# Two transformer layers on eight cores: every engine's order of work rewritten, and fewer products of zeros

## The chip, the cores and the metric

The kernel runs on 8 cores of one Trainium2 chip. Each core does the same program on its own 2 of the 16 batch elements; the cores exchange nothing. The metric is the device time of the slowest core in microseconds. Five engines work side by side on a core, each through its own queue in order, and wait for one another through semaphores: TensorE (PE; its weight loads are PEld), VectorE (DVE), ScalarE (ACT), GpSimd (POOL) and SyncE (SP), which issues most transfers.

## The reference

`x` is 16 x 128 tokens x 128 features, `ctx` has the same shape. Two layers follow one another, each with self-attention, cross-attention over `ctx` and a mixture of 8 experts of which each token takes its best 2:

```
layer 0:  x = layernorm(x + mha(x, x, x))            16 heads of 8, biases
          x = layernorm(x + mha(x, ctx, ctx))
          x = layernorm(x + moe(x))                  relu, 128 -> 512 -> 128, biases
layer 1:  h = x + mha(rms(x), rms(x), rms(x), mask)  no biases, masked
          h = h + mha(rms(h), ctx, ctx, mask2)
          out = h + shared_ffn(rms(h)) + moe(rms(h)) silu
mha:      softmax(q k^T / sqrt(8)) v, then the output projection
moe:      all experts are computed; gate weights of the best 2 of 8, 0 for the rest
```

## The kernel before

A core's two batch elements, b = 0 and 1, are two independent chains. Each goes through four attention stages st = 0 to 3 (layer 0 self, layer 0 cross, layer 1 self, layer 1 cross) and through the experts of layer 0 after st = 1 and of layer 1 after st = 3. Each element has its own four PSUM banks: `SC[0]`, `SC[1]` (scores, hidden layers), `OB`, `TB`.

The order of all work is one list written out by hand, `ORDER` (line 91). A piece is a name and numbers: `s1.0.2.1` is element 0, stage 2, part 1. Each engine's block goes through the whole list with `pieces()` and issues the pieces that are its own. So the list sets, for each engine by itself, the sequence in its queue; across engines only semaphores count. The names that matter here:

- TensorE: `kproj` (keys and values projected), `qproj`, `s1` (four products of 512 columns that give scores for row maxima only), `nt` (the maxima transposed), `s2` (four groups of exact transposed scores), `av` (four groups, attention times values), `tk` (back to tokens), `hb` and `op` (output projection), `fm` (the normalised input transposed), `lg` (router logits), `h` and `y` (an expert's first and second product), `gt`, `b2`.
- ScalarE: `ib` (a 16-bit identity for the masks), `kh`, `qh`, `qf` (keys and queries rounded and kept), `sc`, `ex` (exponentials), `ot1`, `at`, `ns`, `le`, `gc`, `hr`.
- VectorE: `va` (values copied), `ab` (the rest of the keys), `ka` and `qa` (keys and queries spread by head), `mx` (row maxima, four per stage), `nm`, `sd`, `ot0`, `nr` (normalise by the sums), `rs` (residual and moments), `yn`, `masks` (both masks of layer 1 turned into addends), `rank`, `gates`, `hs`, `ad`, `j1`, `j2`, `xb`.
- GpSimd: `kc` (the rest of the spread keys), `ql`, `kb` (queries and keys for the exact scores), `x0` (the input plus a bias, needs the transfers of `rows` and `x_tok`), `pw` (power -0.5), `af`.

`s1` of a stage needs `ka`, `kc`, `qa` and `va`. `s2` needs `kb`, `ql`, the transposed maxima (`sc`, `sd`) and free banks. `y` of expert number x needs `hr` or `hs` of x, and the hidden product of x + 2 needs the bank of x to be read.

Products of zeros: `WARM` is a 16-bit tile of zeros. TensorE multiplies it by itself into a bank that nobody reads. There are 6 such products ahead of everything (`WARM_UP`, line 567) and groups of them through `keep_clock(bank, n)` (line 348), called inside three functions:

```python
# scores1, before the first product of a stage
if st == 0 and b == 0: keep_clock(OB[b], 4)
if st < 2:             keep_clock(SC[0][b], 3)   # after a wait for ab
# scores2, before the first product
if st < 2 and u == 0:  keep_clock(SC[1][b], 2)   # after a wait for mx
# feature_major
if i < 2:              keep_clock(TB[b], 3)      # after a wait for an
```

Transfers: SyncE issues all weights at the start in the order of use and never waits before the end; they are through by 47 us.

## Time and profile before

| | us |
|---|---|
| median of 3 runs (lowest to highest) | 161.33 (161.31 to 161.62) |
| the profiled execution | 160.65 |
| its span, slowest core (6) | 158.9 |
| spans of the cores | 155.9 to 158.9 |
| TensorE busy | 145.9 (92%), 1218 instructions |
| TensorE weight loads busy | 120.0 (76%) |
| VectorE busy | 104.5 (66%) |
| ScalarE busy | 76.4 (48%) |
| GpSimd busy | 48.6 (31%) |

A span runs from a core's first to its last instruction. Busy time of TensorE is the union of modelled durations, so 92% is not 92% of its peak. "PEclk" or "clock" is the share of full speed that TensorE's clock was granted; it has two levels, 2.4 and 1.2 GHz, so a number between them is a mean over a stretch. A float32 product appears as two records. In the chain of waits each step is followed back to what released it.

### The profile page before, as it was taken

What the parts mean: (1) busy time and instruction counts of PE and PEld (TensorE: products, weight loads), DVE (VectorE), ACT (ScalarE), POOL (GpSimd) and SP (SyncE); (2) the same over time, 40 slices, a digit from 0 to 9 for tenths busy, and PEclk for the clock granted to TensorE, in tenths of its full rate; (3) what the DMA queues carried; (4) which work ended last, traced back from release to release, by engine and by line L of the source; (5) the groups of instructions that cost most, each with busy time, mean ns of one, the idle gap of its engine ahead of it and who ended that gap; (6) DMA issues with size and microseconds to landing.
All of it is one profiled execution on the core that took longest, in us unless ns stands there. A gap on an engine that the chain in (4) does not pass through costs nothing.

```text
span 158.9 us, 3414 instructions; the slowest of 8 cores (155.9 to 158.9 us)
## 1 busy us (share of the span) xinstructions
PE 145.9 (92%) x1218; PEld 120.0 (76%) x1218; DVE 104.5 (66%) x320; ACT 76.4 (48%) x209; POOL 48.6 (31%) x94
## 2 busy tenths in 40 slices
...
GB/s 141 166 232 268 248 333 239 288 322 308 319 192 5 0 0 0 4 0 0 4 2 0 0 2 4 0 0 4 0 0 0 6 0 0 0 4 0 0 4 33
DMA packets 7088, 12.42 MB, mean 78 GB/s; under 512 B 920, under 2 KB 2080, under 8 KB 7072
## 3 DMA queue, kind: packets, MB, share of 16 engines
...
q8 instruction: 10, 0.16, 0.4%
q10 hardware_dynamic: 288, 0.08, 0.2%
q14 instruction: 6, 0.05, 0.1%
HBM read 12.07 MB, written 0.13 MB: 77 GB/s over the span
## 4 chain that ended last, share of the span: by engine, by line
PE 79%; DVE 12%; issue 3%; DMA 2%; ACT 1%
PE SC L530 20%; PE TB L550 10%; PE OB L550 9%; DVE MX L786 6%; PE SC L468 5%; PE SC L470 4%; PE OB L481 3%; PE TB L378 3%; PE SC L409 3%; PE SC L465 3%; PE SC L363 2%; DMA XF<-x_feat 2%; PE TB L493 2%; PE TB L348 2%; PE SC L348 2%
## 5 line engine op out<-in xcount | busy, mean ns | idle before, releaser
L1087 POOL TENSOR_TENSOR RD<-RE,EXPN 128x1 f32<-128x1 f32 x12 | 6.6, 550 | 61.3 <-DVE RE L857 34.9
L666 ACT ACTIVATE PT<-SC 128x512 f32<-128x512 f32 x32 | 18.7, 597 | 12.8 <-PE SC L470 12.3
L702 ACT ACTIVATE HT<-SC,CV 128x128 f32<-128x128 f32 x64 | 18.1, 368 | 10.7 <-PE SC L530 7.2
L468 PE MATMUL SC<-QA,A 128*128 128x256 f32 x64 | 21.1, 354 | 2.2 <-ACT QB L657 1.0
L786 DVE TENSOR_REDUCE MX<-SC 128x4 f32<-128x512 f32 x24 | 16.1, 686 | 4.1 <-PE SC L409 3.7
L530 PE MATMUL SC<-XT,W1b 128*128 128x128 f32 x144 | 18.2, 276 | 0.1
L530 PEld LDWEIGHTS SC<-XT,W1b 128*128 128x128 f32 x144 | 17.1, 192 | 0.5 <-issue 0.5
L707 ACT ACTIVATE HT<-SC 128x512 f32<-128x512 f32 x18 | 10.5, 597 | 14.3 <-PE TB L550 7.2
L971 DVE SCALAR_TENSOR_TENSOR HT<-HT,SC 128x512 f32<-128x512 f32 x18 | 12.2, 684 | 7.7 <-ACT HT L707 7.5
L530 PE MATMUL SC<-XT,W1a 128*128 128x128 f32 x128 | 16.9, 278 | 0.0
L470 PE MATMUL SC<-QB,KB 128*128 128x256 f32 x64 | 16.6, 283 | 0.0
L468 PEld LDWEIGHTS SC<-QA,A 128*128 128x128 f32 x64 | 12.5, 195 | 4.5 <-issue 2.0
L530 PEld LDWEIGHTS SC<-XT,W1a 128*128 128x128 f32 x128 | 15.4, 192 | 0.6 <-issue 0.2
L1048 POOL TENSOR_SCALAR A<-AB,CV 128x256 fp32r<-128x256 f32 x24 | 11.7, 502 | 10.9 <-DVE AB L753 10.0
L470 PEld LDWEIGHTS SC<-QB,KB 128*128 128x128 f32 x64 | 12.4, 193 | 0.5
L409 PE MATMUL SC<-A,QA 128*128 128x512 f32 x24 | 12.1, 539 | 0.7 <-DVE MX L786 0.3
L780 DVE TENSOR_SCALAR QA<-QH,CV 128x256 fp32r<-128x256 f32 x16 | 9.3, 619 | 3.4 <-ACT QH L646 3.0
L550 PE MATMUL TB<-W2b,HT 128*128 128x128 f32 x80 | 10.6, 277 | 0.0
L550 PEld LDWEIGHTS TB<-W2b,HT 128*128 128x128 f32 x80 | 9.6, 192 | 0.2 <-issue 0.2
L683 ACT ACTIVATE XT<-OB,CV 128x128 f32<-128x128 f32 x10 | 4.0, 405 | 11.3 <-PE OB L511 11.2
L657 ACT ACTIVATE QB<-TB 32x128 fp32r<-32x128 f32 x16 | 4.3, 268 | 10.0 <-PE TB L433 9.5
L988 DVE SCALAR_TENSOR_TENSOR X<-OB,G,X 128x128 f32<-128x128 f32 x16 | 5.5, 349 | 5.4 <-PE OB L550 4.8
...
## 6 DMA issues: line engine op xcount, KB each, us to landing
...
```

The costliest lines, as they stand in the source:

```text
L409: pe.matmul(o[:], QA[b][:, a, j, :], A[b][:, a], start=st < 2, stop=True, skip_group_check=True).then_inc(s1[b], 1)
L468: pe.matmul(half, A[b][:, a, 2 * c2 + cc, :], QA[b][:, a], start=st < 2, stop=False, skip_group_check=True)
L470: i = pe.matmul(half, KB[b][:, a, 2 * c2 + cc, :], QB[b][:, a], start=False, stop=True, skip_group_check=True)
L530: i = pe.matmul(SC[x % 2][b][:, c * S:(c + 1) * S], W1[l][:, e, c * 128:(c + 1) * 128], XT[(1, 4)[l]][b][:], start=True, stop=True)
L550: i = pe.matmul(y_bank(b, x), HT[x % 2][b][:, c, :], W2[l][:, e, c, :], start=c == 0, stop=c == HC - 1, skip_group_check=True)
L666: act.activation(PT[b][:, u, :], s2_bank(b, u)[:], ACT.Exp).then_inc(ex[b], 1)
L702: i = act.activation(HT[x % 2][b][:, c, :], SC[x % 2][b][:, c * S:(c + 1) * S], ACT.Relu, bias=B1[:, e, c:c + 1])
L707: act.activation(HT[x % 2][b][:].rearrange("p c t -> p (c t)"), SC[x % 2][b][:], ACT.Tanh, scale=0.5).then_inc(th[b], 1)
L780: i = dve.tensor_scalar(QA[b][:, :, j, :], QH[b][:], col(QM + j), None, ALU.mult)
L786: dve.tensor_reduce(MX[b][:, a, j, :], s1_bank(b, g)[:].rearrange("p (c k) -> p c k", c=CS), AX.X, ALU.max).then_inc(mx[b], 1)
L971: dve.scalar_tensor_tensor(HT[x % 2][b][:].rearrange("p c t -> p (c t)"), HT[x % 2][b][:].rearrange("p c t -> p (c t)"), 1.0, SC[x % 2][b] ...
L1048: i = pool.tensor_scalar(A[b][:, :, c, :], AB[b][:], col(CM + c), 1.0, ALU.mult, ALU.mult)
```

## The change

`ORDER` is rewritten from its first to its last piece: 27 of the groups' products of zeros leave, and every engine gets a new sequence. The pieces of real work are the same ones (`j1`, `j2` only get a further number). The calls of `keep_clock` leave `scores1`, `scores2` and `feature_major`; they become pieces of their own, `w0` to `w4`, of which the list uses four once each: `w0.0.0`, `w1.0.0`, `w4.0.0`, `w2.0.0`. The core of the diff, with the list's first rows:

```diff
 ORDER = """
-kproj.0.0 qproj.0.0 kh.0.0 qproj.1.0 kproj.1.0 qh.0.0 ab.0.0 qf.0.0 va.0.0 kc.0.0 qa.0.0 qh.1.0
-ka.0.0 qf.1.0 ql.0.0 kh.1.0 s1.0.0.0 s1.0.0.1 mx.0.0.0 s1.0.0.2 mx.0.0.1 s1.0.0.3 kb.0.0 nm.0.0.0
-mx.0.0.2 nt.0.0.0 sc.0.0.0 ib.0 sd.0.0.0 x0.0 mx.0.0.3 s2.0.0.0 nm.0.0.1 ab.1.0 s2.0.0.1 ex.0.0.0
-ka.1.0 kc.1.0 va.1.0 nt.0.0.1 av.0.0.0 sd.0.0.1 sc.0.0.1 kb.1.0 ex.0.0.1 qa.1.0 s2.0.0.2 s2.0.0.3
...
+w0.0.0 kproj.0.0 va.0.0 kproj.1.0 ib.0 va.1.0 qproj.0.0 kh.0.0 qproj.1.0 qh.0.0 ab.0.0 qf.0.0
+qa.0.0 w1.0.0 kc.0.0 qh.1.0 ka.0.0 qf.1.0 ql.0.0 kh.1.0 qa.1.0 s1.0.0.0 s1.0.0.1 mx.0.0.0
+s1.0.0.2 ab.1.0 kb.0.0 w4.0.0 mx.0.0.1 ka.1.0 kc.1.0 w2.0.0 nm.0.0.0 s1.0.0.3 mx.0.0.2 nt.0.0.0
+sc.0.0.0 ql.1.0 sd.0.0.0 s1.1.0.0 mx.0.0.3 s2.0.0.0 s1.1.0.1 mx.1.0.0 ex.0.0.0 s2.0.0.1 nm.0.0.1
...
+            def zeros_first(b):
+                keep_clock(OB[b], 4)
+            def zeros_keys(b, st):
+                pe.wait_ge(ab[b], st + 1)
+                keep_clock(SC[0][b], 3)
+            def zeros_shift(b, st):
+                pe.wait_ge(mx[b], 4 * st + 2)
+                keep_clock(SC[1][b], 2)
+            def zeros_norm(b, st):
+                pe.wait_ge(an[b], st + 1)
+                keep_clock(TB[b], 3)
+            def zeros_other(b):
+                keep_clock(OB[1 - b], 5)
```

Four stretches of the new list that the prediction speaks of: the end of the first attention's preparation on GpSimd is `kc.0.0 ql.0.0 kb.0.0 kc.1.0 ql.1.0 kb.1.0 x0.0` (before: `kc.0.0 ql.0.0 kb.0.0 x0.0 kc.1.0 kb.1.0 ql.1.0`); in the second attention it is `pw.0.0 kc.0.1 af.0.0 pw.1.0 kc.1.1 ql.0.1 kb.0.1 ql.1.1 af.1.0 kb.1.1` (before: `pw.0.0 kc.0.1 af.0.0 kb.0.1 ql.0.1 pw.1.0 af.1.0 kc.1.1 kb.1.1 ql.1.1`). VectorE has `nm.0.1.1 qa.1.1 sd.0.1.1 masks.0 mx.1.1.0 mx.1.1.1 ot0.0.1 mx.1.1.2 nm.1.1.0 mx.1.1.3 nr.0.1` (before, `masks.0` stands behind `gates.0.0`, where the experts have begun). TensorE goes into the experts with `av.1.1.2 fm.0.1 av.1.1.3 lg.0.0 h.0.0.0 tk.1.1 h.0.0.1 hb.1.1 y.0.0.0` (before: `lg.0.0 h.0.0.0 av.1.1.2 av.1.1.3 h.0.0.1 y.0.0.0 gt.0.0 tk.1.1 b2.0.0 h.0.0.2 h.0.0.3 y.0.0.1 hb.1.1`). In the experts the old list often has two `h` and then two `y`, the new one alternates `h` and `y`.

## Rows read from the trace of the kernel before

**Rows 1.** Spans and mean granted clock of three cores.
```profile
core 0: 158.0 us, clock 0.968
core 1: 157.6 us, clock 1.000
...
core 6: 158.9 us, clock 0.989
```

**Rows 2.** Core 6, busy us (x instructions) of each engine in four stretches.
```profile
4.30:47.20 42.90, 38.77 (x300) 26.72 (x300) 30.94 (x82) 22.51 (x61) 24.06 (x42) 1.00 0.94 268
47.20:84.00 36.80, 36.80 (x322) 34.70 (x320) 21.62 (x83) 21.77 (x78) 6.40 (x11) 1.00 0.01 3
84.00:117.90 33.90, 29.05 (x241) 20.58 (x240) 26.03 (x78) 15.68 (x39) 15.68 (x27) 0.95 0.00 1
117.90:156.80 38.90, 38.54 (x356) 37.22 (x356) 25.75 (x78) 14.90 (x30) 0.55 (x2) 1.00 0.01 1
```

**Rows 3.** Line 530, layer 0's first expert products, on cores 6, 1 and 0.
```profile
L530 PE MATMUL SC<-XT,W1a x56: 275/275/377, 47.2 to 59.2; 128*128 128x128 f32 x56
...
L530 PE MATMUL SC<-XT,W1a x56: 275/275/377, 46.0 to 58.1; 128*128 128x128 f32 x56
...
L530 PE MATMUL SC<-XT,W1a x56: 275/275/377, 45.9 to 57.9; 128*128 128x128 f32 x56
```

**Rows 4.** Groups by line, TensorE: products of zeros on SC.
```profile
L348 PE MATMUL SC<-WARM 128*128 128x512 bf16 x20 | 5.6, 380 | 0.0
```

**Rows 5.** The chain of waits, core 6: start us, us, what.
```profile
61.28 0.65 PE TB L348 x3
```

**Rows 6.** Timeline of core 6, TensorE: start us, us, what [idle before <-releaser].
```profile
0.98 2.74 PE L567 MATMUL SC<-WARM 128*128 128x512 bf16 x6 [0.98 <-DVE WARM L738]
4.30 1.19 PE L363 MATMUL SC<-XF,WA 128*128 128x128 f32 x4 [0.58 <-DMA XF<-x_feat]
...
10.65 0.82 PE L409 MATMUL SC<-A,QA 128*128 128x512 f32 x2
...
18.70 0.70 PE L409 MATMUL SC<-A,QA 128*128 128x512 f32 x2 [0.21 <-DVE QA L780]
...
30.23 0.70 PE L409 MATMUL SC<-A,QA 128*128 128x512 f32 x2 [0.18 <-issue]
```

**Rows 7.** Timeline of core 6, VectorE.
```profile
7.47 0.92 DVE L780 TENSOR_SCALAR QA<-QH,CV 128x256 fp32r<-128x256 f32 x2 [0.18 <-ACT QH L646]
...
11.28 1.29 DVE L786 TENSOR_REDUCE MX<-SC 128x4 f32<-128x512 f32 x2 [1.90 <-PE SC L409]
...
16.57 1.87 DVE L780 TENSOR_SCALAR QA<-QH,CV 128x256 fp32r<-128x256 f32 x2
...
21.98 0.26 DVE L836 RECIPROCAL RS<-TB 128x16 f32<-128x16 f32 x1
...
41.28 0.25 DVE L836 RECIPROCAL RS<-TB 128x16 f32<-128x16 f32 x1
...
50.26 0.49 DVE L910 TENSOR_SCALAR MZ<-MI 128x256 f32<-128x256 int32 x2
...
52.44 0.17 DVE L926 TENSOR_TENSOR MF<-MF 128x4 f32<-128x4 f32 x1
```

**Rows 8.** Timeline of core 6, GpSimd.
```profile
13.31 0.45 POOL L1077 TENSOR_TENSOR BS<-RV 128x128 f32<-128x128 f32 x1 [2.21 <-DMA Xin<-x_tok]
...
15.24 1.11 POOL L1048 TENSOR_SCALAR A<-AB,CV 128x256 fp32r<-128x256 f32 x2 [0.25 <-DVE AB L749]
```

**Rows 9.** Timeline of core 6, TensorE, in stage 2 of element 1.
```profile
92.73 0.38 PE L408 MATMUL SC<-MA,IDB 128*128 128x512 bf16 x1 [1.35 <-DVE VA L775]
...
94.92 0.33 PE L511 MATMUL OB<-CV,YN 128*128 128x128 f32 x1 [1.11 <-DVE YN L903]
```

**Rows 10.** Core 0, busy us of each engine, then clock, DMA share, GB/s.
```profile
10.00:12.00 2.00, 1.00 (x3) 0.44 (x4) 1.97 (x4) 0.13 (x1) 1.42 (x2) 0.94 0.92 280
12.00:16.00 4.00, 3.97 (x25) 2.74 (x24) 3.80 (x11) 1.91 (x5) 3.51 (x7) 0.61 0.95 242
```

More of the change, by code:

```diff
@@ new lines @@
+mx.1.0.2 s2.0.0.2 x0.0 nt.1.0.0 ot0.0.0 s2.0.0.3 ex.0.0.2 sd.1.0.0 sc.1.0.0 mx.1.0.3 av.0.0.2
+ex.0.0.3 s2.1.0.0 nm.1.0.1 av.0.0.3 ex.1.0.0 nt.1.0.1 s2.1.0.1 sd.1.0.1 sc.1.0.1 av.1.0.0 ot1.0.0
+s2.1.0.2 ex.1.0.1 tk.0.0 ex.1.0.2 av.1.0.1 nr.0.0 s2.1.0.3 av.1.0.2 ot0.1.0 ex.1.0.3 hb.0.0
+kproj.0.1 at.0.0 kh.0.1 va.0.1 av.1.0.3 op.0.0 rs.0.0 ot1.1.0 tk.1.0 ab.0.1 kproj.1.1 pw.0.0
+nr.1.0 kh.1.1 kc.0.1 yn.0.0 hb.1.0 va.1.1 at.1.0 fm.0.0 ab.1.1 ns.0.0 op.1.0 rs.1.0 qproj.0.1
+af.0.0 qh.0.1 qf.0.1 pw.1.0 qa.0.1 kc.1.1 yn.1.0 s1.0.1.0 fm.1.0 s1.0.1.1 mx.0.1.0 ns.1.0
@@ new lines @@
+s1.0.1.2 qproj.1.1 mx.0.1.1 s1.0.1.3 ql.0.1 qf.1.1 mx.0.1.2 qh.1.1 nm.0.1.0 mx.0.1.3 nt.0.1.0
+sc.0.1.0 sd.0.1.0 kb.0.1 nm.0.1.1 qa.1.1 nt.0.1.1 sc.0.1.1 sd.0.1.1 s1.1.1.0 ql.1.1 masks.0
+s2.0.1.0 s1.1.1.1 ex.0.1.0 s2.0.1.1 s1.1.1.2 ex.0.1.1 s2.0.1.2 af.1.0 av.0.1.0 ex.0.1.2 s2.0.1.3
+mx.1.1.0 kb.1.1 av.0.1.1 ex.0.1.3 s1.1.1.3 mx.1.1.1 av.0.1.2 ot0.0.1 av.0.1.3 mx.1.1.2 ot1.0.1
+nm.1.1.0 tk.0.1 mx.1.1.3 nt.1.1.0 nr.0.1 sc.1.1.0 sd.1.1.0 hb.0.1 nm.1.1.1 at.0.1 s2.1.1.0
+nt.1.1.1 op.0.1 ex.1.1.0 sd.1.1.1 s2.1.1.1 rs.0.1 sc.1.1.1 av.1.1.0 ex.1.1.1 s2.1.1.2 av.1.1.1
@@ new lines @@
+y.1.0.0 ad.0.0.7 gc.1.0 j1.0.0 b2.1.0 h.1.0.2 ad.1.0.0 pw.0.2 xb.1.0 j2.0.0 y.1.0.1 hr.1.0.2
+h.1.0.3 ad.1.0.1 pw.0.3 y.1.0.2 yn.0.2 hr.1.0.3 fm.0.2 h.1.0.4 ad.1.0.2 ns.0.2 kproj.0.2 hr.1.0.4
+va.0.2 qproj.0.2 y.1.0.3 kh.0.2 qh.0.2 ab.0.2 qf.0.2 h.1.0.5 qa.0.2 kc.0.2 ka.0.2 y.1.0.4
+hr.1.0.5 ql.0.2 ad.1.0.3 s1.0.2.0 ad.1.0.4 h.1.0.6 mx.0.2.0 kb.0.2 s1.0.2.1 hr.1.0.6 h.1.0.7
+mx.0.2.1 y.1.0.5 nm.0.2.0 nt.0.2.0 s1.0.2.2 hr.1.0.7 ad.1.0.5 sd.0.2.0 y.1.0.6 mx.0.2.2 sc.0.2.0
+s1.0.2.3 ad.1.0.6 y.1.0.7 mx.0.2.3 s2.0.2.0 nm.0.2.1 ad.1.0.7 nt.0.2.1 j1.1.0 s2.0.2.1 ex.0.2.0
@@ new lines @@
+sc.0.2.1 sd.0.2.1 av.0.2.0 pw.1.2 ex.0.2.1 s2.0.2.2 j2.1.0 av.0.2.1 ex.0.2.2 s2.0.2.3 av.0.2.2
+ot0.0.2 pw.1.3 ex.0.2.3 mz.0.2 cw.0.2 av.0.2.3 yn.1.2 fm.1.2 ot1.0.2 ns.1.2 tk.0.2 kproj.1.2
+nr.0.2 kh.1.2 qproj.1.2 va.1.2 kproj.0.3 ab.1.2 qh.1.2 qf.1.2 qa.1.2 hb.0.2 kc.1.2 kh.0.3 at.0.2
+ka.1.2 op.0.2 ql.1.2 va.0.3 s1.1.2.0 rs.0.2 s1.1.2.1 mx.1.2.0 pw.0.4 s1.1.2.2 ab.0.3 kb.1.2
+mx.1.2.1 s1.1.2.3 yn.0.3 nm.1.2.0 fm.0.3 kc.0.3 mx.1.2.2 ns.0.3 nt.1.2.0 sc.1.2.0 qproj.0.3
+sd.1.2.0 mx.1.2.3 s2.1.2.0 qf.0.3 qh.0.3 nm.1.2.1 s2.1.2.1 ex.1.2.0 ql.0.3 qa.0.3 nt.1.2.1
```

98 lines of the change are left out of this document (37 added, 61 removed).

## The prediction

> **What bounds the kernel now.** I read the spans of the cores first, because the time is that of the slowest core. Core 6 has 158.9 us, core 1 157.6 us [rows 1]. The profiled execution took 160.65 us, so 1.75 us lie around the span. The median of the three shown runs is 161.33 us, 0.68 us above it; I work against 160.65 and add 0.68 at the end.
>
> Then busy time by stage on core 6 [rows 2]. I cut the span where the work changes kind: the attentions of layer 0 (4.3 to 47.2 us), its experts (to 84.0), the attentions of layer 1 (to 117.9), its experts (to 156.8). In both expert stages TensorE is the bound: busy 36.80 of 36.80 us and 38.54 of 38.90. There only removed TensorE work shortens anything. In both attention stages no engine is full: TensorE 38.77 of 42.90 and 29.05 of 33.90, VectorE 30.94 and 26.03, GpSimd 24.06 and 15.68. The bound is the chain through all of them, that is, the order.
>
> The last view is where the first expert product of layer 0 starts: 47.2 us on core 6, 46.0 on core 1, 45.9 on core 0 [rows 3]. Span minus start is 111.7, 111.6 and 112.1 us. So the cores differ in the first stage and hardly after it, although core 1 kept clock 1.000 and the other two had falls to half clock [rows 1]. What the change gains must be gained mostly before that start.
>
> **Part 1, the zeros.** Before, there are 6 ahead of everything and 36 in `keep_clock`: 20 on SC [rows 4], 12 on TB and 4 on OB. After, 6 + 4 + 3 + 5 + 2 = 20 remain, all for the first attention. 27 leave and 5 are new. One group of three holds the chain for 0.65 us [rows 5], 0.22 us each, so 27 are 5.9 us of TensorE. Most stood where TensorE waited anyway. Sure is the group inside the expert stage, at 61.28 us: TensorE is full there [rows 2], so 0.65 us go. The others are priced through the walk below.
>
> **Part 2, the front.** `w0` puts 4 zeros directly behind the 6 warm-up ones, ahead of the first projection. Ten zeros from 0.98 us, at the 2.74/6 = 0.43 us (rounded down for the tail of the last) of the first six, end at 5.25 us; the first projection started at 4.30 [rows 6]. That is 0.95 us late. `kproj.1.0` now stands before `qproj.0.0`, and `ib.0` is ScalarE's first piece and waits for the constants. Against that, the first score product of core 6 started at 10.65, behind four zeros and slow projections; TensorE reaches it sooner once the projections run at full clock, and then VectorE sets it. VectorE needs `va` twice, `ab`, `qa` (0.92 us [rows 7]), `ka`: I come to about 9.7 us. On a core with an early start it is rather 0.7 us later than before. Bounds -1.0 to +1.5; I take what it does inside the walk.
>
> **Part 3, batch 1 no longer waits for `x0`.** In GpSimd's queue `x0.0` stood ahead of `kc.1.0`, and it idled 2.21 us for x_tok until 13.31 us; `kc.1.0` began at 15.24 [rows 8], and batch 1's first scores at 18.70 [rows 6]. After, `kc.1.0`, `ql.1.0`, `kb.1.0` go first. VectorE does `ab.1.0` after its first row maximum and `ka.1.0` after its second, so batch 1's scores start at about 13.8 us, 4.9 us sooner. The price is paid by batch 0: its row maxima (1.29/2 = 0.65 us each [rows 7]) now stand behind `qa.1.0`, `ab.1.0`, `ka.1.0`, so its second score product moves about 1 us back.
>
> **Part 4, the walk to the experts.** I lay the new order's pieces one behind another with the durations of before and hang them on batch 0's milestones: first normalisation 21.98 us [rows 7], first scores of its second attention 30.23 [rows 6], second normalisation 41.28 [rows 7], first expert product 47.2 [rows 3]; the intervals are 8.25, 11.05 and 5.9 us.
> The first milestone comes at about 21.5: the late front is paid back, since three pieces of batch 1 (`ab`, `ka`, `qa`, together 3.3 us before by rows of this kind, `qa` alone 1.87 [rows 7]) are done already instead of standing in between.
> In the first interval 0.65 us of zeros leave the way between `yn.0.0` and its transpose; the rest stays: 7.7 us, so 29.2.
> In the second, GpSimd is nearly full. It makes `kc.1.1` ahead of `ql.0.1` and `kb.0.1`; I put the end of `kb.0.1` at 33.4 and of `kb.1.1` at 37 us. So batch 0's second score product is at about 33.9 and not sooner. VectorE next has `masks.0`, which takes 52.44 + 0.17 - 50.26 = 2.35 us [rows 7] and moved here out of the expert stage, where a full TensorE hid it. It stands ahead of `mx.1.1.0`, which comes at about 36.1. In its time TensorE and ScalarE do batch 0's second scores and exponentials, which don't need VectorE; behind it stand two row maxima of batch 1, `ot0.0.1`, two more maxima (0.65 each [rows 7]) and then the second normalisation: 36.1 + 4 x 0.65 + 0.5 = 39.2. What shortens the interval from 11.05 to 10.0 is that `qa.1.1` and batch 1's row maxima are ready when their turn comes, as batch 1 is about 4 us ahead. If that lead is gone, the masks cost up to 2.35 us.
> In the third, one zero group of 0.65 us leaves, less a few waits: 5.4 us, so 44.6 against 47.2, 2.6 us sooner. Bounds: 0.5 (masks fully on the chain) to 4 us (all of batch 1's lead). I take 2.6, nearer the upper end, because the lead of 4 is larger than the 2.35.
>
> Three small terms at the border: the last value products of batch 1, two groups of 0.22 us, are already done, +0.45. `hb.1.1` now stands ahead of `y.0.0.0`, while `nr.1.1` on VectorE stands behind `rank.0.0`; TensorE waits there, -0.5 (0 to -1). The zeros of part 1, +0.65.
>
> **Part 5, layer 1's attentions.** There are no zeros there before either. `va` now precedes `ab` and is done while ScalarE makes `kh`. TensorE waited 1.35 us for it before batch 1's scores [rows 9]; but `qa` and `ka` must still end first, so only 0.2 us is won there. `fm.0.3` moves behind the scores of `s1.1.2.2`, which waited 1.11 us behind it [rows 9]. `kc.1.3` goes earlier in GpSimd's queue. Together I take +0.8 us, between -0.5 and +2. Layer 1's experts have the same products in another alternation, with about 0.15 us of slack for each `hs`: 0, at worst -0.5.
>
> **Part 6, the clock.** This speaks against the change. On core 0 TensorE was busy 1.00 us of 10 to 12 us, and the granted clock was 0.61 from 12 to 16 [rows 10], so for some of it at the lower of the two levels (1.2 GHz). Lulls like that will be bare of zeros: at 12 to 15 us, and at about 31 to 33.5 us, where TensorE has two short transposes while GpSimd makes `kb.0.1`. What follows the second lull is dense (four second scores, three first scores and values in about 4.5 us). What a fall takes from TensorE, by rows 10, is 0.06 x 2 + 0.39 x 4 = 1.7 us; core 0's mean of 0.968 over 158.0 us [rows 1] is 5.1 us, three falls. What they took from the time was less: core 0 has two of them after the start of the experts, and there, by span minus start, it lost 0.5 us to core 1, which had none [rows 1, 3]. Per core I count one or two more, and the slowest core has the unlucky ones: -1.0 us, between 0 and -3.4.
> The Trainium skill, "TensorE: Matmul & The Clock Gate", section "Loop structure matters more than you think", says to keep matmuls back to back so that TensorE stays warm. Rows 10 agree that a thin stretch is followed by the low level; by that rule the removed zeros would be paid back in clock, and the case is my third rival.
>
> A second rule only touches the price of parts 3 and 4. `qa` took 0.92 us at 7.47 and 1.87 us at 16.57, when GpSimd was at work beside it [rows 7].
> The Trainium skill, "SBUF — State Buffer", section "Who interferes with whom", calls the port pair of VectorE and GpSimd an exclusive lock, where the second to issue waits. The rows agree in kind; by it the walk, in which GpSimd is fuller, would be up to 1 us longer.
>
> **Sum.** 2.6 + 0.45 + 0.65 - 0.5 + 0.8 - 1.0 = 3.0 us. 160.65 - 3.0 = 157.65; with 0.68 the median is 158.3 us.
>
> **Rivals.**
> *The chain swallows it.* Masks on VectorE's chain (-2.1 more) leave 0.9 us: 160.4 us. For it: GpSimd's 24.06 of 42.9 us is pushed together, and the front starts 0.95 us later. Against: batch 1's scores can't wait for `x0` any more.
> *The slowest core gains more.* Core 6 was late by 1.2 us against core 1 at the start of the experts, through slow first projections. If ten zeros in a row bring all cores to full clock early, and masks cost nothing, 1.4 and 0.9 more come: 156.0 us.
> *The clock takes it back (slower).* Without zeros each core falls in the dense work after its lulls. At 1.7 us a fall, three more on the slowest core are 5.1 us against 4.0 gained without the clock term: 1.1 us slower, 162.4 us. It decides from 2.4 such falls on. For it: rows 10, and eight cores to draw from. Against: core 0's falls cost a third of that.
> *The change does nothing*, as stalls replace stalls: 161.3.
>
> **How the numbers follow.** Forecast 158.3 (own range 156.8 to 159.9): 0.56. Chain: 0.18, of which 0.02 end within 0.2% and 0.02 above. More: 0.08. Clock: 0.13. Nothing: 0.05, of which 0.03 within 0.2%. 0.2% (0.3 us) is about what can be told from no change here. Faster 0.56 + 0.14 + 0.08 + 0.01 = 0.79; same 0.05; slower 0.13 + 0.02 + 0.01 = 0.16. The range 156.0 to 161.6 leaves out some 0.05 below and 0.14 above.
>
> **What would show it.** The first expert product of core 6's successor at 43.5 to 45.5 us. Batch 1's first scores near 14 us, `kc.1.0` ahead of `x0`. `masks` between 33 and 37 us, with no TensorE wait behind it for `mx.1.1.0`'s scores. Cores nearer together at the start of the experts than the 1.3 us of rows 3. Granted clock under 1 in 12 to 18 or 33 to 38 us on several cores. The forecast is wrong if the experts start later than 46.5 us, or if the third stage grows by over 1 us.

## The result, and the profile after

The changed kernel takes 165.95 us (median of 4, 165.90 to 166.74), the kernel before on the same chip 161.32 us. The ratio is 1.0317, with a 95% interval of 1.0244 to 1.0389: slower, 4.6 us, where 3.0 us faster was forecast. The profiled execution took 165.96 us with a span of 164.2. Ratios, here and below, compare executions in the usual state of the chip alone, while a median in us is over all executions of its kernel, so the two can differ.

Spans and granted clock of three cores after; the answering rows are [rows 1].

```profile
core 0: 164.2 us, clock 0.958
...
core 4: 162.0 us, clock 0.979
...
core 6: 163.5 us, clock 0.958
```

Core 0 after, by stage (length, busy us and instructions of TensorE, weight load, VectorE, ScalarE, GpSimd, then clock, DMA share, GB/s), against core 6 in [rows 2], and three stretches of its first stage.

```profile
4.30:51.40 47.10, 38.22 (x296) 25.45 (x294) 33.43 (x90) 23.73 (x63) 24.79 (x42) 0.89 0.81 244
51.40:87.00 35.60, 35.37 (x301) 34.30 (x301) 20.24 (x75) 20.82 (x76) 6.22 (x11) 1.00 0.01 2
87.00:122.40 35.40, 30.38 (x243) 19.75 (x240) 27.21 (x79) 15.58 (x39) 15.72 (x27) 0.95 0.00 1
122.40:162.00 39.60, 39.28 (x356) 37.34 (x356) 25.88 (x77) 14.91 (x30) 0.55 (x1) 1.00 0.01 1
...
32.00:34.00 2.00, 1.83 (x8) 1.18 (x6) 1.68 (x4) 0.76 (x3) 1.90 (x4) 0.68 1.00 332
34.00:38.00 4.00, 1.98 (x8) 1.39 (x7) 3.80 (x9) 1.33 (x6) 3.82 (x8) 0.50 0.98 324
38.00:42.00 4.00, 4.00 (x22) 3.16 (x22) 3.37 (x8) 1.79 (x3) 1.90 (x2) 0.50 1.03 333
```

The first stage is 4.2 us longer than core 6's of before and holds no more TensorE work: busy 38.22 us in 47.10, where it was 38.77 in 42.90. Core 0's first expert product answers to [rows 3]:

```profile
L539 PE MATMUL SC<-XT,W1a x128: 270/275/377, 51.4 to 82.4; 128*128 128x128 f32 x128
```

51.4 us against 45.9. I cut every core at four points: the first expert product of layer 0, the last second-layer product of layer 0, and the same two of layer 1. The table has the median over the eight cores.

| | before | after |
|---|---|---|
| experts of layer 0 start at | 45.5 (44.8 to 47.2) | 51.0 (50.2 to 51.4) |
| from there to their last product | 35.8 | 34.6 |
| on to layer 1's first expert product | 34.8 | 36.2 (35.4 on cores 3, 4 and 7) |
| on to its last product | 38.2 | 39.0 |

So 5.5 us are lost before the experts, 1.2 us gained in them, 0.6 to 1.4 lost in layer 1's attentions and 0.8 in its experts.

TensorE's timeline of core 0 after: start, length, line, operands, [idle before <- releaser].

```profile
27.88 0.33 PE L511 MATMUL OB<-CV,AN 128*128 128x128 f32 x1 [0.54 <-DVE AN L859]
28.14 0.33 PE L520 MATMUL OB<-CV,YN 128*128 128x128 f32 x1
...
31.20 0.47 PE L426 MATMUL SC<-A,QA 128*128 128x512 f32 x1 [1.41 <-issue]
...
35.62 0.48 PE L450 MATMUL TB<-CV,NM 128*128 128x128 f32 x1 [1.38 <-DVE NM L813]
36.75 0.77 PE L426 MATMUL SC<-A,QA 128*128 128x512 f32 x1 [0.65 <-issue]
37.31 0.41 PE L481 MATMUL SC<-QA,A 128*128 128x256 f32 x1
```

L520 at 28.14 is batch 0's `fm.0.0`, and in front of it now stands L511 at 27.88, batch 1's `hb.1.0`. Batch 0's second attention begins at 31.20. Its second score product comes at 37.31, behind batch 1's `s1.1.1.0` at 36.75, which waited for its own query copy (on VectorE from 35.47 to 36.64). VectorE and GpSimd of the same core:

```profile
10.53 0.69 DVE L805 TENSOR_REDUCE MX<-SC 128x4 f32<-128x512 f32 x1
11.13 0.60 DVE L768 SCALAR_TENSOR_TENSOR AB<-SC,CV,KHM 128x128 fp32r<-128x128 f32 x2
11.65 0.68 DVE L805 TENSOR_REDUCE MX<-SC 128x4 f32<-128x512 f32 x1
12.24 0.85 DVE L784 TENSOR_SCALAR A<-AB,CV 128x256 fp32r<-128x256 f32 x2
...
37.01 0.96 DVE L929 TENSOR_SCALAR MZ<-MI 128x256 f32<-128x256 int32 x2
...
40.02 0.17 DVE L945 TENSOR_TENSOR MF<-MF 128x4 f32<-128x4 f32 x1
40.22 1.29 DVE L805 TENSOR_REDUCE MX<-SC 128x4 f32<-128x512 f32 x2
```

```profile
34.50 1.04 POOL L1088 TENSOR_SCALAR KB<-A 64x1024 fp32r<-64x1024 f32 x1
```

Batch 1's copies (L768, L784) stand between batch 0's row maxima; the masks take 37.01 to 40.19; `kb.0.1` ends at 35.54.

The two normalisations of batch 0 on core 0, and the first products of its second attention: after, VectorE; before, VectorE and then TensorE.

```profile
22.77 0.26 DVE L855 RECIPROCAL RS<-TB 128x16 f32<-128x16 f32 x1 [1.62 <-PE TB L506]
...
45.38 0.26 DVE L855 RECIPROCAL RS<-TB 128x16 f32<-128x16 f32 x1 [0.48 <-PE TB L506]
```

```profile
20.67 0.26 DVE L836 RECIPROCAL RS<-TB 128x16 f32<-128x16 f32 x1
...
39.99 0.25 DVE L836 RECIPROCAL RS<-TB 128x16 f32<-128x16 f32 x1
```

```profile
28.93 0.70 PE L409 MATMUL SC<-A,QA 128*128 128x512 f32 x2 [0.18 <-issue]
...
32.80 0.35 PE L468 MATMUL SC<-QA,A 128*128 128x256 f32 x1 [0.58 <-DVE QB L810]
```

Batch 0's milestones on core 0, before and after, read from the two timelines (start of each piece, us):

| | s1.0.0.0 | s2.0.0.0 | hb.0.0 | fm.0.0 | s1.0.1.0 | s2.0.1.0 | hb.0.1 | first expert |
|---|---|---|---|---|---|---|---|---|
| before | 8.85 | 12.50 | 21.61 | 25.83 | 28.93 | 32.80 | 40.62 | 45.9 |
| after | 9.99 | 14.77 | 24.01 | 28.14 | 31.20 | 37.31 | 46.02 | 51.4 |
| late by | 1.14 | 2.27 | 2.40 | 2.31 | 2.27 | 4.51 | 5.40 | 5.5 |

Batch 1 is earlier: its first scores at 13.96 instead of 17.39 us and `hb.1.0` at 27.88 instead of 29.70. The first expert product takes batch 0 alone.

### The profile page after: what moved, and what is told of

Same layout as the page of the kernel before. It is cut to its first block, busy times and chain, and to the rows that moved or that the text cites. A ratio compares the mean times of both kernels' runs of the same rounds, so it can differ in the third digit from the quotient of the medians.

```text
span 164.2 us, 3370 instructions; the slowest of 8 cores (162.0 to 164.2 us)
## 1 busy us (share of the span) xinstructions
PE 146.6 (89%) x1196; PEld 118.0 (72%) x1196; DVE 106.9 (65%) x320; ACT 76.5 (47%) x209; POOL 49.2 (30%) x94
## 4 chain that ended last, share of the span: by engine, by line
PE 77%; DVE 15%; ACT 4%; issue 3%; DVEq 0%
PE SC L539 19%; PE TB L559 9%; PE OB L559 8%; PE SC L481 6%; PE SC L483 5%; PE OB L494 4%; DVE MX L805 3%; PE SC L426 3%; PE SC L478 3%; DVE A L784 3%; DVE QA L799 2%; PE SC L494 2%; PE TB L506 2%; PE TB L402 2%; PE SC L576 2%
## 5 line engine op out<-in xcount | busy, mean ns | idle before, releaser
L721 ACT ACTIVATE HT<-SC,CV 128x128 f32<-128x128 f32 x64 | 18.2, 368 | 12.8 <-PE SC L539 7.7
L481 PE MATMUL SC<-QA,A 128*128 128x256 f32 x64 | 22.9, 375 | 0.5 <-DVE QB L829 0.3
L539 PE MATMUL SC<-XT,W1b 128*128 128x128 f32 x144 | 19.0, 277 | 0.1
L483 PE MATMUL SC<-QB,KB 128*128 128x256 f32 x64 | 18.4, 306 | 0.0
L426 PE MATMUL SC<-A,QA 128*128 128x512 f32 x24 | 13.1, 563 | 3.4 <-issue 2.1
L481 PEld LDWEIGHTS SC<-QA,A 128*128 128x128 f32 x64 | 13.7, 214 | 2.8 <-issue 2.3
L483 PEld LDWEIGHTS SC<-QB,KB 128*128 128x128 f32 x64 | 13.8, 216 | 0.8
L1007 DVE SCALAR_TENSOR_TENSOR X<-TB,G,X 128x128 f32<-128x128 f32 x16 | 5.6, 350 | 6.8 <-PE TB L559 6.6
L426 PEld LDWEIGHTS SC<-A,QA 128*128 128x128 f32 x24 | 5.0, 213 | 5.1 <-issue 2.9
```

The costliest lines, as they stand in the source:

```text
L426: pe.matmul(o[:], QA[b][:, a, j, :], A[b][:, a], start=st < 2, stop=True, skip_group_check=True).then_inc(s1[b], 1)
L481: pe.matmul(half, A[b][:, a, 2 * c2 + cc, :], QA[b][:, a], start=st < 2, stop=False, skip_group_check=True)
L483: i = pe.matmul(half, KB[b][:, a, 2 * c2 + cc, :], QB[b][:, a], start=False, stop=True, skip_group_check=True)
L539: i = pe.matmul(SC[x % 2][b][:, c * S:(c + 1) * S], W1[l][:, e, c * 128:(c + 1) * 128], XT[(1, 4)[l]][b][:], start=True, stop=True)
L721: i = act.activation(HT[x % 2][b][:, c, :], SC[x % 2][b][:, c * S:(c + 1) * S], ACT.Relu, bias=B1[:, e, c:c + 1])
L1007: dve.scalar_tensor_tensor(X[b][:], y_bank(b, x), share, X[b][:], ALU.mult, ALU.add)\
```

## The experiments

All have the new kernel's functions; only the list of pieces differs, so the edits are given in pieces. "Start" is the median over the cores of the first expert product (45.5 before, 51.0 changed). Ratios are to the kernel before, with their 95% intervals.

**1. Zeros back in the new order.**

```diff
+ w1.b.st ahead of s1.b.st.0, w2.b.st ahead of s2.b.st.0, w3.b.i ahead of fm.b.i, as before
```

> The changed kernel's order with all groups of zeros of the old functions put back ahead of the same pieces (three before the first score product, two before the first second-score product, three before fm of both first stages): 27 more products of zeros, 5.9 us of TensorE. Theory A (the fall to half clock at 33 to 43 us is what costs): the clock stays at 1.00 there, the first expert product of layer 0 moves from 51.4 to about 46 us and the time from 165.95 to 161 to 162.5 us. Theory B (the new order itself is slower: masks on VectorE, kb.0.1 late on GpSimd): the clock may stay up, but the experts start no sooner than 49.5 us and the time is 165 us or more.

Measured 168.15 us, ratio 1.0407 (1.0342 to 1.0472), start 51.25. Core 0 in the stretches shown above:

```profile
32.00:34.00 2.00, 1.81 (x8) 0.96 (x9) 1.49 (x3) 0.46 (x1) 1.90 (x5) 1.00 1.03 302
34.00:38.00 4.00, 2.50 (x12) 1.29 (x13) 3.88 (x10) 1.67 (x6) 3.49 (x6) 1.00 1.01 324
38.00:42.00 4.00, 4.00 (x37) 2.91 (x35) 3.87 (x11) 2.37 (x4) 2.19 (x3) 1.00 1.04 328
```

The clock is 1.00 where it had been 0.50, and the experts start no sooner. The zeros take time of their own, though, so this run alone can't tell whether a gain in clock and their cost cancel.

The spans of single cores can. In the four executions of the changed kernel, seven of the 32 spans belong to a core that was granted 0.989 or 0.990 on the mean: they are 162.5 to 162.7 us (median 162.6). Cores of the kernel before with the same mean clock took 157.3 us (median; 155.8 to 159.6). Nine spans of the changed kernel are at 0.958 or 0.959: 163.3 to 164.8 us (median 163.8), where the kernel before has 159.2 to 160.4 at 0.957 to 0.959 (median 159.65). So with the mean clock alike the new order is 4 to 5 us longer, and between its own cores at 0.99 and at 0.958 lie some 1.2 us.

**2. The old order with nine zeros behind the six of the warm-up.** (The new order has fourteen.)

```diff
- w1.1.0 w2.1.0, w1 and w2 of the second attention, all w3
  (w0.0.0 w1.0.0 stay ahead of s1.0.0.0, w2.0.0 ahead of s2.0.0.0)
```

> The old order with zeros only in the first attention of element 0 (6 + 4 + 3 + 2 products), 27 fewer than before. Theory A (clock): some cores fall to half clock between 12 and 48 us, the time is 162 to 165 us. Theory B (order): without zeros the old order is 0.5 to 1.5 us faster than 161.3, since 0.65 us leave the expert stage, and no long fall is seen.

162.49 us (all ten executions), ratio 1.0038 (0.9990 to 1.0086, over seven of them), start 46.65 but spread over 44.9 to 49.5; the expert stage is 35.2 instead of 35.8 us. So the order, and not the missing zeros, makes most of the loss. But the falls that the first theory spoke of are there: from 4 to 49 us the four cores that start at 44.9 to 45.8 have a mean clock of 0.96, the four that start at 47.5 to 49.5 have 0.89 to 0.92. The priced 0.65 us come true in the expert stage and are lost again ahead of it.

**3 and 4. One step of the second attention undone, in the new order.**

```diff
- masks.0 ahead of s2.0.1.0
+ masks.0 behind gates.0.0
```

> The changed kernel with masks.0 put back behind gates.0.0 in the list, nothing else. In the changed kernel masks hold VectorE from 37.0 to 40.2 us. Theory A (clock): TensorE at half clock is the chain in that stretch and VectorE has slack, so the time stays within 1 us of 165.95. Theory B (order): mx.1.1.0 comes 2 to 3 us sooner and the time falls to 163 to 164.

166.82 us, ratio 1.0334 (1.0265 to 1.0403), start 51.15, expert stage 35.1 instead of 34.6. Taking the masks off this place gains nothing, and in the expert stage they cost 0.5 us.

```diff
- kc.1.1 ... ql.0.1 ... kb.0.1
+ ql.0.1 kb.0.1 kc.1.1
```

> The changed kernel with ql.0.1 and kb.0.1 ahead of kc.1.1 in GpSimd's queue. Then kb.0.1 ends near 33.6 instead of 35.5 us and kc.1.1 ends near 35.5. Both theories: if the wait for kb.0.1 makes the lull of TensorE at 34 to 37 us, the lull shortens. Theory A: if the clock still falls the time stays near 165; if the fall vanishes or shortens it goes to 162 to 163. Theory B: 1 to 2 us sooner in any case, 164 to 165.

167.14 us, ratio 1.0347 (1.0279 to 1.0416), start 51.75. GpSimd's order is not it either: on core 0 `kb.0.1` ended at 34.44 instead of 35.54 us, and `s2.0.1.0` still came at 37.82, as TensorE's queue has `s1.1.1.0` first (37.26), which waited for its own query copy (35.77 to 37.16).

**5 and 6. The list cut at the gate logits, one half old and one half new.**

```diff
- (new list up to lg.0.0)
+ (old list up to lg.0.0, with its zeros)
```

> This kernel has the order of before, with all its zeros, up to the gate logits of layer 0 (the last piece ahead of the expert stage), and the new order from there on. Theory A (the loss is made by the order ahead of the expert products; from 45.5 us as a median over the cores the start of the experts went to 51.0): the experts start at 45.0 to 46.5 again on the undisturbed cores, and what is left of the change is the later order, +0.8 to +1.5 in the second attentions, +0.5 in the last experts, -0.65 to -1.2 in the first experts: 161.5 to 163.0 us, a ratio of 1.001 to 1.010. Theory B (the loss is as much the later order's, and the early one only moves it): 163.5 to 165.5 us.

> The mirror image: the new order, with its 15 zeros, up to the gate logits of layer 0, and the order of before from there on (with the three zeros of fm.1.1). Theory A: the experts start at 50.5 to 51.5 on every core and the time is 164.5 to 166.0 us, a ratio of 1.020 to 1.029. Theory B: 162.0 to 164.0 us. If the two parts simply add, the excess of this kernel and that of the kernel with the old early part sum to the 4.6 us of the whole change.

Old early part: 163.22 us, ratio 1.0162 (1.0117 to 1.0208), start 47.25; stages 34.7, 35.4 to 36.4, 39.0. New early part: 164.78 us, ratio 1.0272 (1.0214 to 1.0330), start 50.75; stages 35.7, 34.3 to 35.2, 38.3. The stages behind the start keep the length that their own order gives them, whatever stands ahead. The excesses, 1.6% and 2.7%, sum to more than 3.2%; both kernels hold batch 1's last value products ahead of the experts, which experiment 8 prices at 0.7%; the rest is within the intervals.

**7. The old list without the last zeros.**

```diff
- w3.1.1
```

> The order of before with all its zeros but the three of fm.1.1, 0.65 us on TensorE in the middle of the first expert stage. If removing zeros is worth what the prediction put on them where TensorE is never idle: 160.4 to 160.9 us, a ratio of 0.995 to 0.997, and the expert stage 0.6 to 0.7 us shorter. If these zeros were idle time's, or the last cores wait for a weight's transfer at the end: 161.2 to 161.5 us, no change. Against the old order with only 15 zeros (162.49 us) it tells what the zeros in front of the experts are worth: theory C says that they keep the clock up and that their loss cost 1.5 to 2 us.

159.98 us, ratio 0.9950 (0.9910 to 0.9990), start 45.65, expert stage 35.2. Three products in a full TensorE are worth their own 0.65 us, and all other zeros stay. This is the faster version that came of the study, by 0.5%, its interval just below 1.

**8. The same, with batch 1's last value products ahead of the experts.**

```diff
- lg.0.0 h.0.0.0 ex.1.1.3 rank.0.0 av.1.1.2 ... av.1.1.3 ... ot1.1.1
+ av.1.1.2 ex.1.1.3 av.1.1.3 ot1.1.1 lg.0.0 h.0.0.0
```

> The order of before without the three zeros of fm.1.1, and one thing of the new order: batch 1's last two value products and its last exponential of layer 0 (av.1.1.2, ex.1.1.3, av.1.1.3, ot1.1.1) stand ahead of the gate logits and the first expert product, not behind them. Theory A (it is this that puts the experts 1.7 us later where everything up to the gate is the old order): the experts start 1.0 to 1.8 us later than with the same kernel without it, the expert stage is 0.5 us shorter, and the time is 160.8 to 161.6 us against 160.0. Theory B (these products fill idle time of TensorE, as the first expert product waits for batch 0's norm anyway): the experts start where they did, the stage is 0.5 shorter, 159.3 to 159.8 us, and it is the masks, made ahead of the gate by VectorE, that made the 1.7.

160.75 us, ratio 1.0018 (0.9981 to 1.0055). Core 0's first expert product with experiment 7's list, then with this one:

```profile
L538 PE MATMUL SC<-XT,W1a x128: 272/275/377, 45.5 to 76.9; 128*128 128x128 f32 x128
```

```profile
L538 PE MATMUL SC<-XT,W1a x128: 272/275/378, 47.1 to 78.5; 128*128 128x128 f32 x128
```

The start moves from 45.65 (45.2 to 46.3 over the cores) to 47.1 (46.8 to 48.6) and the stage stays 35.1 to 35.2 us: these two groups put the experts behind batch 1's last exponential, and give next to nothing back.

**9 and 10. The list cut between the two attentions.**

```diff
- (old list up to kproj.0.1)
+ (new list up to kproj.0.1), the old one behind it; and the mirror image
```

> The new order up to the first key product of the second attention (kproj.0.1), which takes in the first attention of layer 0 and its zeros; behind it the order of before with its zeros. Theory A1 (half of the early loss is the first attention, where batch 0 was put back for batch 1: its second score product came at 14.8 instead of 12.5 us): the experts start at 47.5 to 48.5 and the time is 163.0 to 164.5 us. Theory A2 (the 2.3 us of the first attention are paid back when batch 1 finds its work done, and the loss is that of the second attention alone): experts at 45.5 to 46.5, time 161.0 to 162.0 us.

> The order of before, with its zeros, up to the first key product of the second attention, and the new order from there: the mirror image of the kernel that had the new first attention. Theory A (a late batch 0 in the first attention is what the experts wait for, and it is passed on whole): the new second attention starts with batch 0 3 us earlier, the experts start at 47 to 48.5 and the time is 162.5 to 164.0 us. Theory B (each half's order is worth nothing with the other's; the loss comes from wherever the two batches' spacing is changed): the experts start at 50 or later, 165 us or more, as in the mirror image.

165.61 us, ratio 1.0285 (1.0218 to 1.0353), start 50.35; the mirror image 167.14 us, ratio 1.0413 (1.0341 to 1.0484), start 51.45. Both theories missed the first, and the second theory's time came true in the mirror image: each half by itself makes the whole loss. In the mirror image `hb.0.0` came at 24.72 us on core 3 (20.96 before) although the first score products were about as early (8.89, 8.25 before). The reason is in the cut: `kproj.0.1` stands ahead of batch 0's norm in the old list and behind `hb.0.0` in the new one, so both kernels have the tail of the first attention in the new order. Experiment 13 moves that tail alone.

**11. The front alone.**

```diff
- (old list up to s1.0.0.0)
+ (new list up to s1.0.0.0)
```

> Only the front is new, up to batch 0's first score product: zeros before the first key product, key products of both batches first, both value copies and batch 1's query copy ahead of batch 0's scores. From s1.0.0.0 on the order and the zeros are those of before. Theory A1 (the front's delay of 1.1 us at s1.0.0.0 is passed on whole, and the other 2 us at hb.0.0 come from batch 1's pieces among batch 0's): hb.0.0 at 22.7 (21.6 before, 24.0 changed), the experts at 46.5 to 47, the time 161.8 to 162.8 us. Theory A2 (the front is paid back, batch 1's query copy being done): experts at 45.5 to 46, 160.5 to 161.5 us. Theory A3 (the front makes the whole 3 us): 163.5 or more.

161.55 us, ratio 1.0052 (1.0016 to 1.0087), start 46.3. On core 3 the first scores came 2.1 us later than before, `hb.0.0` 0.9 later: some is paid back, 0.8 us stay.

**12. Batch 1's copies among batch 0's row maxima.**

```diff
- mx.0.0.0 ... mx.0.0.1 ... s2.0.0.0 nm.0.0.1 ab.1.0 s2.0.0.1 ex.0.0.0 ka.1.0
+ mx.0.0.0 ... ab.1.0 mx.0.0.1 ka.1.0 ... s2.0.0.0
```

> The order and the zeros of before, with two pieces moved as in the new order: the band copy and the key copy of batch 1 (ab.1.0, ka.1.0) stand among batch 0's row maxima and not behind its second score product. Theory A (these two take VectorE's time between mx.0.0.0 and mx.0.0.3, 3.0 us apart before and 4.1 changed): batch 0's second score product comes 1.0 to 1.3 us later, the experts start at 46.5 to 47 on the undisturbed cores, and the time is 0.5 to 1.3 us over that of before: a ratio of 1.003 to 1.008. Theory B (the delay is made up where batch 1's work is then missing): the experts start at 45.5 and the ratio is 0.998 to 1.001.

Ratio 0.9975 (0.9912 to 1.0038), start 45.8. This ratio rests on four of ten executions (159.38 to 161.68 us). Leaving out only the one of 179.47 us, the median is 162.01, where the kernel before has 160.85 by the same count, so a loss of 0.7% is not excluded, and whether the move costs anything stays open. On core 3 of the profiled execution (159.79 us) the second score product comes 4.36 us behind the first (8.85 to 13.21) where it was 3.65 (8.25 to 11.90), so the gap is 0.7 us wider, and no more than 0.3 of it is left at the experts.

**13. The tail of the first attention alone.**

```diff
- nr.0.0 s2.1.0.0 ... hb.0.0 at.0.0 nm.1.0.1 ... op.0.0 ... s2.1.0.1 s2.1.0.2
+ s2.1.0.0 nm.1.0.1 ... s2.1.0.1 ... s2.1.0.2 ... nr.0.0 s2.1.0.3 ... hb.0.0 ... at.0.0 ... op.0.0
```

> The order and the zeros of before, but the tail of the first attention as in the new order: batch 1's shift, second score products and first exponentials (nm.1.0.1, s2.1.0.x, ex.1.0.x) ahead of batch 0's norm, transposes and output projection (nr.0.0, hb.0.0, at.0.0, op.0.0). From the second attention's band copy on it is the old order. Theory A: hb.0.0 comes at 24.5 instead of 21.0 us, as in the kernel with the new second attention behind the old first, most of it stays, and the experts start at 47.5 to 49: 162.5 to 164.5 us, a ratio of 1.010 to 1.022. Theory B (TensorE and VectorE do the same work in another order and batch 0 catches up before its second scores): experts at 45.5 to 46.5, a ratio of 0.998 to 1.004.

166.28 us, ratio 1.0313 (1.0243 to 1.0383), start 51.0 (48.9 on core 3, the one with clock 0.999). This single stretch costs as much as the whole change (1.0317). On core 3, VectorE, TensorE and GpSimd:

```profile
21.67 0.29 DVE L858 TENSOR_TENSOR AN<-TB,RS 128x128 f32<-128x128 f32 x1
...
30.17 1.71 DVE L798 TENSOR_SCALAR QA<-QH,CV 128x256 fp32r<-128x256 f32 x2 [2.41 <-ACT QH L664]
```

```profile
23.42 0.41 PE L493 MATMUL SC<-PT,VA 128*9 128x128 f32 x8
23.76 0.33 PE L510 MATMUL OB<-CV,AN 128*128 128x128 f32 x1
...
27.82 0.33 PE L519 MATMUL OB<-CV,YN 128*128 128x128 f32 x1 [0.74 <-DVE YN L880]
...
31.97 0.70 PE L425 MATMUL SC<-A,QA 128*128 128x512 f32 x2 [1.86 <-issue]
```

```profile
29.96 1.04 POOL L1087 TENSOR_SCALAR KB<-A 64x1024 fp32r<-64x1024 f32 x1
```

And core 3 of the kernel before, in the same three views:

```profile
20.33 0.29 DVE L840 TENSOR_TENSOR AN<-TB,RS 128x128 f32<-128x128 f32 x1
...
27.56 0.62 DVE L780 TENSOR_SCALAR QA<-QH,CV 128x256 fp32r<-128x256 f32 x2 [1.28 <-ACT QH L646]
```

```profile
20.96 0.27 PE L498 MATMUL OB<-CV,AN 128*128 128x128 f32 x1
...
28.28 0.70 PE L409 MATMUL SC<-A,QA 128*128 128x512 f32 x2 [0.18 <-issue]
```

```profile
26.64 1.04 POOL L1069 TENSOR_SCALAR KB<-A 64x1024 fp32r<-64x1024 f32 x1
```

Batch 0's norm (AN) is ready at 21.96 and its transpose `hb.0.0` runs at 23.76: it stands 1.8 us in TensorE's queue behind batch 1's scores and values (before, 20.62 to 20.96). That is 2.8 us with the norm's own delay. Then `qa.0.1` (QA) takes 1.71 instead of 0.62 us, as it now falls into the time of `kb.0.1` on GpSimd, 29.96 to 31.00, and of the instruction behind it. Together 3.9 us; 3.7 of them stand at batch 0's first scores of the second attention (31.97 against 28.28), and core 3's experts are late by the same 3.7 (48.9 against 45.2). The other cores start later still, at mean clocks of 0.958 to 0.989. Nine kernels here have this tail (the changed one, experiments 1, 3, 4, 6, 9, 10, 13 and 15): their starts are 49.85 to 51.75. The ten that keep the old tail in the old list start at 45.5 to 47.25. Experiment 14, the old tail in the new list, falls out of this.

**14. The same stretch undone in the new order.**

```diff
- av.0.0.3 ex.1.0.0 nt.1.0.1 s2.1.0.1 ... tk.0.0 ... nr.0.0 ... hb.0.0 ... at.0.0 ... op.0.0 rs.0.0
+ av.0.0.3 ot1.0.0 tk.0.0 ex.1.0.0 nr.0.0 kproj.0.1 hb.0.0 kh.0.1 at.0.0 nt.1.0.1 op.0.0 s2.1.0.1 ...
```

> The new order with one stretch of the first attention turned back: batch 0's last value product, its norm, transposes and output projection (ot1.0.0, tk.0.0, nr.0.0, hb.0.0, at.0.0, op.0.0, rs.0.0) stand ahead of batch 1's second shift and of its three last score products. Theory A (this is what holds batch 0 back in the new order too): hb.0.0 comes at 22.5 instead of 24.0 us, the second attention starts 1.5 us earlier or more, the experts start at 48 to 49.5, and the time is 163.0 to 164.5 us. Theory B (the new second attention has a limit of its own, as it was as late with the old first attention's front and middle): hb.0.0 at 22.5, but the experts at 50.5 or later and the time 165.3 to 166.5 us.

169.92 us, ratio 1.0554 (1.0489 to 1.0618), start 52.5: the slowest kernel of all. `hb.0.0` did come at 22.8 us, and then this, on core 3, GpSimd, VectorE, TensorE:

```profile
25.36 0.56 POOL L1105 TENSOR_TENSOR RD<-RE,EXPN 128x1 f32<-128x1 f32 x1 [7.23 <-DVE RE L875]
```

```profile
29.07 0.26 DVE L854 RECIPROCAL RS<-TB 128x16 f32<-128x16 f32 x1 [1.82 <-PE TB L505]
29.36 0.29 DVE L858 TENSOR_TENSOR AN<-TB,RS 128x128 f32<-128x128 f32 x1
29.57 0.34 DVE L880 TENSOR_SCALAR YN<-RR,MV,RD 128x128 f32<-128x128 f32 x1
```

```profile
29.71 0.33 PE L510 MATMUL OB<-CV,AN 128*128 128x128 f32 x1
29.96 0.33 PE L519 MATMUL OB<-CV,YN 128*128 128x128 f32 x1
```

Batch 0's root (RD) is done at 25.92 us, 1.6 us sooner than on core 3 of the changed kernel (27.56), and its normalised row `yn.0.0` comes at 29.57, 1.7 us later than there (27.85): in VectorE's queue it stands behind batch 1's norm (`nr.1.0`, 29.07), in TensorE's `fm.0.0` behind `hb.1.0`. So batch 0's root was ready sooner and its row then waited 3.6 us for batch 1, whose work now stood behind batch 0's. What one batch wins ahead of such a place, where a queue passes from one batch to the other, is lost at it.

**15. Three places of the second attention undone together.**

```diff
- s1.1.1.0 masks.0 s2.0.1.0 s1.1.1.1 ... s2.0.1.1 s1.1.1.2
+ s2.0.1.0 ... s2.0.1.3 s1.1.1.0 s1.1.1.1 s1.1.1.2 (and kb.0.1 ahead of kc.1.1, masks.0 behind gates.0.0)
```

> The new order, with three places of the second attention turned back towards batch 0: TensorE takes batch 1's second score products (s1.1.1.x) behind batch 0's last one (s2.0.1.3) and not among them, GpSimd makes batch 0's key tail (kb.0.1) before batch 1's key copy (kc.1.1), and VectorE makes the masks behind the gate. Theory A (batch 0 is what the first expert product waits for, and these three places hold it back): s2.0.1.0 comes at 35 and not at 37.3 us, the experts start at 48.5 to 49.5 on the undisturbed cores instead of 51.0, and the time is 164.0 to 165.0 us. Theory B (the second attention is as long as all engines' work for both batches, whatever the order): the experts start at 50.5 or later, 165.5 to 167 us, as in the two kernels that turned back one of these places.

166.03 us, ratio 1.0369 (1.0281 to 1.0456), start 49.85. `s2.0.1.0` came at 35.85 us on core 2 instead of 37.04. So these places cost 1.2 us at the start (49.85 against 51.0). The time did not fall with it: the expert stage took 35.2 instead of 34.6 us with the masks in it, and the slowest core still started at 51.3.

**16 and 17. The new order in layer 1 alone, whole and only up to its first expert product.**

```diff
- (old list from kproj.0.2)
+ (new list from kproj.0.2); then the same only up to h.0.1.0
```

> The order and the zeros of before through all of layer 0 up to the first key product of layer 1's attentions (kproj.0.2), and the new order from there to the end. The prediction priced this part at +0.8 us in the attentions and nothing in the experts. Theory A (the stages' lengths in the changed kernel are its own, whatever stood ahead): attentions +0.6 to +1.3, last experts +0.7, the time 1.3 to 2.0 us over that of before, a ratio of 1.008 to 1.012. Theory B (they grew because layer 0's new order hands over later or in another spacing): a ratio of 0.999 to 1.004.

> As the kernel with the new layer 1, but from the first expert product of layer 1 (h.0.1.0) on the old order again; only the three attentions before it and the scores of the fourth are in the new order. Theory A (the last experts' +0.7 us belong to how their pieces are laced with each other and with the last attention, so they go away here): the stage from the first expert product to the last is 38.2 to 38.3 us again and the ratio is 0.7 us / 161 = 0.004 lower than that of the kernel with all of layer 1 new. Theory B (the last stage is longer because of what the attentions hand over): 39.0 us still.

Whole: 162.45 us, ratio 1.0093 (1.0057 to 1.0129), the last stage 39.0 us. Up to `h.0.1.0`: 161.88 us, ratio 1.0055 (1.0022 to 1.0088), the last stage 38.3. The attentions took 35.4 us at least in both, where the same stretch takes 34.3 at least in most experiments with the old order there. The stage before them is longer too, 36.2 instead of 35.8 us, as layer 1's first pieces stand in it. (These two texts give the prediction's 0.8 us without its sign; it was a gain.) The groups by line, TensorE, 116 to 157 us, whole and then only the attentions:

```profile
L538 PE MATMUL SC<-XT,W1b 128*128 128x128 f32 x144 | 19.0, 277 | 0.1
```

```profile
L538 PE MATMUL SC<-XT,W1b 128*128 128x128 f32 x144 | 18.2, 276 | 0.1
```

The same 144 first-layer products of nearly the same mean length occupy 19.0 us in the new alternation and 18.2 in the old, and TensorE has next to no idle time there (39.28 us busy of 39.60 in the changed kernel). But 19.0 against 18.2 does not show where the stage's 0.7 us go: busy time is a union of modelled durations, and each change to another line adds the end of one. Counted from start to start, a change from a first-layer to a second-layer product takes 0.11 us in both kernels, as long as two products of one group. The order of the pieces makes the stage longer; what in it does is not shown.

**18. The residual out of batch 1's way, in the old order.**

```diff
- ... x0.0 ... kc.1.0 ... kb.1.0 (and w3.1.1)
+ ... kc.1.0 ... kb.1.0 x0.0
```

> The order of before without the three zeros of fm.1.1, and with the residual's first sum (x0.0, which waits for its load on GpSimd, 2.21 us in the profile of before) behind batch 1's key copy and key tail (kc.1.0, kb.1.0). The prediction's part 3 says that batch 1's first attention no longer waits for it. Theory A (batch 1's lead is worth nothing, since the first expert product takes batch 0 alone): kb.1.0 comes 1 to 2 us earlier, the experts start where they did, 159.8 to 160.3 us. Theory B (batch 1's pieces stand in TensorE's and VectorE's queues ahead of batch 0's, so their wait is batch 0's wait): the experts start 0.5 to 1 us earlier and the time is 159.0 to 159.5 us, a ratio of 0.988 to 0.991.

160.01 us, ratio 0.9950 (0.9916 to 0.9984), start 45.5: the same as experiment 7. The 2.21 us that GpSimd waited [rows 8] were worth nothing, and not because batch 1's lead is: there was no lead. On core 0 `kb.1.0` began at 14.75 us, in experiment 7 at 14.77. [rows 8] show why: `kc.1.0` at 15.24 was released by `ab.1.0` on VectorE, not by `x0`. What a lead of batch 1 alone is worth was not tested.

## Why the prediction was wrong, step by step

- *What bounds the kernel.* The reading held: gains and losses ahead of the experts move the end, and stages behind keep their length (experiments 5, 6, 15 to 17).
- *Part 1, zeros.* The group at 61.28 us was priced at 0.65 and gave 0.6 (experiments 2 and 7).
- *Part 2, the front.* The scores were put at 9.7 and came at 9.27 on core 6 and 9.99 on core 0. That the late front "is paid back" was half right: alone it leaves 0.8 us at the start (experiment 11).
- *Part 3.* Batch 1's first scores were put at 13.8 and came at 13.96; batch 0's second score product was put 1 us back and moved 2.27 on core 0 with the front in it. Its heading failed: the last wait of `kc.1.0` was for `ab.1.0` and not for `x0`, and moving `x0` alone brought batch 1 nothing (experiment 18). No experiment found a gain in time from batch 1's lead.
- *Part 4, the walk.* This is the step that failed. Against the forecast, the milestones of batch 0 on core 0:

  | | first norm | from it to `s1.0.1.0` | to the second norm | to the first expert | together |
  |---|---|---|---|---|---|
  | before | at 20.67 | 8.26 | 11.06 | 5.9 | 45.9 |
  | after | at 22.77 | 8.43 | 14.18 | 6.0 | 51.4 |
  | change forecast | -0.5 | -0.55 | -1.05 | -0.5 | -2.6 |
  | change measured | +2.1 | +0.2 | +3.1 | +0.1 | +5.5 |

  The first column: I laid batch 1's shift, scores and values and batch 0's norm on their engines one by one, and not in the queue that they share. Moved alone, that stretch makes a ratio of 1.0313 (experiment 13). The third column: `kb.0.1` was put at 33.4 and ended at 35.54, and TensorE's queue had `s1.1.1.0` ahead of `s2.0.1.0`, which I had named nowhere; undoing these two together with the masks gives 1.2 us back at the start (experiment 15), and the rest of this interval was not taken apart. The masks, feared for up to 2.35 us, cost nothing where they stand, and their leaving the expert stage, priced at nothing, was worth 0.5 us (experiment 3).
- *The border.* Batch 1's last value products were priced as a gain of 0.45 us. They are a loss of about 0.8 us in time (159.98 to 160.75; by the ratios 1.1): the start is 1.45 us later, the stage at most 0.1 shorter (experiment 8). The 0.5 us feared for `hb.1.1` did not show: with the masks back the new order's stage is 35.1 us (experiment 3), the old one's without the three zeros 35.2 (experiment 7).
- *Part 5.* A gain of 0.8 us was forecast in layer 1's attentions; alone they lose 0.5% (experiment 17), and the last experts, put at 0, another 0.8 us (experiment 16).
- *Part 6 and the rival "the clock takes it back".* The rival had the sign, and it is not the cause. Core 0 did fall to the lower level (1.2 GHz) from about 33 to 43 us, but with the zeros back the clock was 1.00 there and the time 168.15, and with the mean clock alike the new order is 4 to 5 us longer (experiment 1). The term of 1.0 us is near the 1.2 us that lie between the changed kernel's cores at 0.99 and at 0.958, but how many more falls its slowest core has was not counted. In the old order the same removal spreads the starts to 49.5 us and takes back what it gave (experiment 2).

What stays open: the sizes don't add. The tail of the first attention alone makes as much as the whole change, although the changed kernel loses 3.1 us in the second attention; and undoing the tail in the new list made it worse (14). One part of the first is in the rows: of experiment 13's 3.7 us, 1.1 come from `qa.0.1` beside `kb.0.1`, and in the changed kernel `qa.0.1` took 0.61 us (core 0, from 30.49). Experiment 14's rows show one mechanism for that, a batch waiting behind the other in a queue; that it explains every pair was not shown.
